# FFN tiles spread over the projection tiles, two x tiles outside uT's memory, and two steps of the next sequence behind the last residual addition

### What does this kernel compute?

```python
# x: [32, 2048, 1024]; 16 heads of 64; 8 experts with 64 hidden units
def attn(x):
    q, k, v = split_heads(x @ W_qkv.T)
    q, k = rope(q), rope(k)
    p = softmax(causal(q @ k.T / 8))
    return merge_heads(p @ v) @ W_o.T

def ffn(x):
    z = layernorm(x) * ln_g + ln_b
    z_bn = batchnorm(mean_over_sequence(z))
    probs = softmax(z_bn @ Wr + br)
    e = argmax(probs)                      # one expert for each sequence
    h = relu(z @ W_down[e] + b_down[e])
    return (h @ W_up[e] + b_up[e]) * max(probs)

x = x + attn(layernorm(x))
x = x + ffn(x)
```

### What does the change do?

The planner puts four Y tiles behind each seven P tiles (behind the second, fourth, sixth and seventh) in place of one behind each second P tile with the last two at the end. The x tiles 12 and 13 of the sequences 1 to 3 get two buffers xs of their own, in the memory of the even pairs' q and k, with semaphores of their own; they are loaded once the scores of the last even pair are done. The first uT copy of the next sequence waits for the normalisations up to tile 11 in place of 13. The second uT copy and the third normalised tile of the next sequence come directly behind the x1 addition of tile 15. GpSimd waits for the stores of xs and for the last normalisation before it writes the next sequence's first q and k.

```diff
     for n, r in enumerate(range(nqb, npair * nqb)):
         items.append(("P", r))
-        if n % 2 == 1:
-            items.append(("Y", n // 2))
-    items += [("Y", y) for y in range((npair - 1) * nqb // 2, 16)]
+        if n % 7 in (1, 3, 5, 6):
+            items.append(("Y", 4 * (n // 7) + (1, 3, 5, 6).index(n % 7)))
...
+    xs = [at(f"xs{i}", [128, D], F32, spare + 4096 * i) for i in range(2)]
...
-        return xu[t - 8] if t < 14 else xr[t - 14]
+        if t < 12:
+            return xu[t - 8]
+        return xs[t - 12] if t < 14 else xr[t - 14]
...
             if t == 0 and s1 > 0:
-                e.wait_ge(s_t, n - 2)
+                e.wait_ge(s_t, n - 4)
                 for i in range(8):
-                    e.wait_ge(s_su[i], 16 * (2 * s1 if i < 6 else s1))
+                    e.wait_ge(s_su[i], 16 * (2 * s1 if i < 4 else s1))
...
-                if t + 1 < NT:
+                if t + 1 < NT and (s == 0 or t > 0):
                     evac1(n + 1)
-                if t + 2 < NT:
+                if t + 2 < NT and (s == 0 or t > 0):
                     apply1(n + 2)
...
                 if s + 1 < BC and t == NT - 1:
                     evac1(n1)
                 x1add(s, t)
+                if s + 1 < BC and t == NT - 1:
+                    evac1(n1 + 1)
+                    apply1(n1 + 2)
                 stats2(s, t)
                 if t >= 1:
                     norm2(s, t - 1)
...
                 e.wait_ge(s_rtp, 2 * q + 1)
+                for i in range(2):
+                    e.wait_ge(s_ss[i], 16 * s)
+                e.wait_ge(s_t, s * NT)
...
-            elif t < 14:
+            elif 12 <= t < 14:
+                e.wait_ge(s_s, s * NS + (NPAIR - 1) * SPP)
+            elif t < 12:
                 e.wait_ge(*x1_stored(s, t - 8))
                 e.wait_ge(s_t, s * NT + t - 7)
```

More of the change, by code:

```diff
@@ L326, in build_program @@
     s_sr = [sem(f"xr_st{i}") for i in range(2)]
+    s_xs = [sem(f"xs_ld{i}") for i in range(2)]
+    s_ss = [sem(f"xs_st{i}") for i in range(2)]
     s_su = [sem(f"xu_st{i}") for i in range(8)]
@@ L351, in x_tile @@
             return xv[t - 8]
-        return xu[t - 8] if t < 14 else xr[t - 14]
+        if t < 12:
+            return xu[t - 8]
+        return xs[t - 12] if t < 14 else xr[t - 14]
     def x_loaded(s, t):
         if t < 8:
-            return s_xu[t], 16 * (2 * s + 1 if t < 6 else s + 1)
+            return s_xu[t], 16 * (2 * s + 1 if t < 4 else s + 1)
         if s == BC - 1:
             return s_xv[t - 8], 16
-        return (s_xu[t - 8], 16 * (2 * s + 2)) if t < 14 else (s_xr[t - 14], 16 * (9 * s + 1))
+        if 12 <= t < 14:
+            return s_xs[t - 12], 16 * (s + 1)
+        return (s_xu[t - 8], 16 * (2 * s + 2)) if t < 12 else (s_xr[t - 14], 16 * (9 * s + 1))
     def x1_stored(s, t):
         if t < 8:
-            return s_su[t], 16 * (2 * s + 1 if t < 6 else s + 1)
-        return (s_su[t - 8], 16 * (2 * s + 2)) if t < 14 else (s_sr[t - 14], 16 * (9 * s + 1))
+            return s_su[t], 16 * (2 * s + 1 if t < 4 else s + 1)
+        if 12 <= t < 14:
+            return s_ss[t - 12], 16 * (s + 1)
+        return (s_su[t - 8], 16 * (2 * s + 2)) if t < 12 else (s_sr[t - 14], 16 * (9 * s + 1))
     def y_loaded(q, t):
```

### What did one profiled run look like?

How to read it: one execution, slowest core, us unless ns; L and a number is a source line. 1 busy time by engine, 2 the same in 40 slices (tenths; PEclk the granted TensorE clock), 3 DMA queues, 4 the chain that set the end, 5 groups by cost and what they waited for, 6 DMA issues and landing times.

```text
span 2159.6 us, 72631 instructions; the slowest of 8 cores (2124.8 to 2159.6 us)
## 1 busy us (share of the span) xinstructions
PE 1987.0 (92%) x26600; PEld 1098.5 (51%) x26600; DVE 1129.4 (52%) x2128; ACT 1356.2 (63%) x1755; POOL 1209.3 (56%) x1300
## 2 busy tenths in 40 slices
PE   5999999998989999979899999997999999999885
PEld 3455555544545555544444555554454555555342
DVE  5544444378544544439644454452975454545384
ACT  2377777855367777765426777776442777777560
POOL 0467677644167767735225677764433776677260
PEclk9999999999999999999888999999999999999995
DMA  9110000467211212178411122116851221211804
GB/s 227 51 21 13 13 15 10 111 165 215 89 31 54 77 52 61 52 197 241 140 60 31 51 63 69 51 61 177 222 188 50 51 61 51 71 51 52 225 1 166
DMA packets 52734, 193.58 MB, mean 90 GB/s; under 512 B 6446, under 2 KB 6574, under 8 KB 52146
## 3 DMA queue, kind: packets, MB, share of 16 engines
q1 hardware_dynamic: 42482, 153.27, 20.6%
q0 software_dynamic: 9920, 35.68, 10.5%
HBM read 163.75 MB, written 58.72 MB: 103 GB/s over the span
## 4 chain that ended last, share of the span: by engine, by line
PE 73%; DVE 11%; issue 6%; DMA 5%; ACT 4%; POOL 1%; DVEq 0%; SPq 0%; ACTq 0%; POOLq 0%
PE ps L448 25%; PE ps L498 18%; PE ps L434 12%; PE ps L399 10%; ACT PT L766 4%; DVE xu L845 2%; PE ps L411 2%; DMA xu<-x 2%; DVE st6b L851 2%; DMA xr<-x_d 2%; PE ps L377 1%; DVE st6b L852 1%; PE ps L591 1%; DMA xa<-x 1%; DVE t L865 1%
## 5 line engine op out<-in xcount | busy, mean ns | idle before, releaser
L766 ACT ACTIVATE PT<-ps 128x1024 bf16<-128x1024 f32 (+3 forms) x1280 | 1094.3, 895 | 340.4 <-PE ps L434 319.4
L448 PE MATMUL ps<-PT,ones_b 64*64 64x512 bf16 (+3 forms) x5120 | 717.0, 354 | 30.3 <-DVE rb L827 23.8
L448 PE MATMUL ps<-PT,vsb 64*64 64x512 bf16 (+3 forms) x5120 | 716.7, 354 | 15.1 <-issue 4.2
L498 PE MATMUL ps<-uT,wqkb 64*64 64x512 bf16 x7168 | 483.3, 380 | 6.6 <-DVE t1b L818 5.5
L1052 POOL TENSOR_TENSOR qks<-qks,ropeB_s 128x512 f32<-128x512 f32 x256 | 329.5, 1287 | 222.4 <-DVE t1b L818 222.4
L448 PEld LDWEIGHTS ps<-PT,ones_b 64*64 64x64 bf16 x5120 | 318.3, 105 | 158.0 <-issue 103.7
L448 PEld LDWEIGHTS ps<-PT,vsb 64*64 64x64 bf16 x5120 | 318.1, 105 | 136.7 <-issue 81.5
L1068 POOL TENSOR_SCALAR_AFFINE_SELECT PT<-PT 128x256 bf16<-128x256 bf16 x512 | 205.7, 410 | 219.4 <-ACT PT L766 216.0
L826 DVE COPY nrm<-ps 128x512 f32<-128x512 f32 x128 | 88.5, 691 | 441.7 <-PE ps L448 425.6
L498 PEld LDWEIGHTS ps<-uT,wqkb 64*64 64x64 bf16 x7168 | 232.8, 107 | 141.7 <-issue 47.0
L434 PE MATMUL ps<-qk1q,qk1k 64*64 64x512 bf16 (+3 forms) x2560 | 245.8, 357 | 27.6 <-ACT PT L766 22.9
(11 more groups left out here) (100 smaller groups left out, 1905.1 us busy)
## 6 DMA issues: line engine op xcount, KB each, us to landing
xa<-x SPq DMA_DIRECT2D x64, 512.0 KB, 5.2
xu<-x SPq DMA_DIRECT2D x50, 512.0 KB, 19.6
xr<-x_d SPq DMA_DIRECT2D x48, 512.0 KB, 3.6
out<-xr SPq DMA_DIRECT2D x48, 512.0 KB, 2.8
x_d<-xu SPq DMA_DIRECT2D x42, 512.0 KB, 9.2
wqkb<-wqk POOLq DMA_DIRECT2D x32, 512.0 KB, 6.4
wvb<-wv POOLq DMA_DIRECT2D x16, 512.0 KB, 14.1
wob<-wo POOLq DMA_DIRECT2D x16, 512.0 KB, 16.5
```

The costliest lines, as they stand in the source:

```text
L448: ins = e.matmul(bank(4 + total)[64 * h:64 * h + 64, sg:512], ones_b[r, :] if total else vsb[r, v:v + 64], PT[I % NPT][r, 512 * h + sg:512 ...
L498: ins = e.matmul(bank(6 + w)[m:m + 64, :], wqk[P % 2][rr, col:col + 64], uT[rr, c * S + qb * 512:c * S + qb * 512 + 512], start=(x == 0), ...
L766: e.activation(dst, src, AF.Exp, bias=-CSHIFT, scale=0.125).then_inc(s_exp, 1)
```

### What were the times without the change?

| what | value |
|---|---|
| time, median of 3 runs | 2139.81 us (2138.69 to 2140.12) |
| profiled execution, span of the slowest core (core 2) | 2159.6 us |
| spans of all cores in it | 2124.8 to 2159.6 us |
| busy: PE (matmul) | 1987.0 us (92%) |
| busy: ACT, POOL, DVE | 1356.2, 1209.3, 1129.4 us |
| PE's waits for ACT's exponentials (L434) | 38.0 us in 78 |
| PE's waits for DVE's normalised tile (L377) | 30.1 us in 5, longest 16.7 |
| PE's waits for DVE's accumulator copies (L448) | 27.9 us in 18, longest 7.2 |
| PE's waits for DVE's uT copy (L399) | 6.7 us in 3, longest 2.3 |
| VectorE's waits for an xr load at the end of attention | 9.8, 9.3 and 10.0 us, one in each of sequences 2, 3 and 4 |

### What happened to the run time?

New time over old: 1.0176, so slower.

The changed kernel takes 2179.2 us (median of 4 executions: 2174.41, 2178.38, 2180.01 and 2322.39) against 2139.97 us. Some executions, among them 2322.39 us here and 2158.66 and 2158.95 us of the run with the handover alone, have one die at a lower granted clock and are left out of all comparisons. The ratio is then 1.0176, with a 95% interval of 1.016 to 1.0192: the change makes the kernel slower by 38 us. The profiled execution's slowest core is core 6, span 2176.8 us. Core 2, whose rows stand ahead of the prediction, had a granted clock of 0.83 in its third V stage, which took 111.2 us in place of 96.3.

The account below looks back on a forecast made before the run. It took TensorE to work without a break in steady attention (92% of the span), with gains only at attention's tail and the handovers: 2139.8 - 22.5 - 11 = 2106 us, range 2092 to 2124 us.

Parts of the forecast that it names:

- The step that failed: Steady attention stretch, TensorE 92% busy: the change only moves four short matmul groups of two FFN tiles, counted as nothing.
- The load of FFN tile 15: Tail of attention, sequences 2, 3 and 4: VectorE's 9.84 us wait goes, 7.5 us gained three times, 22.5 us.
- The handovers from one sequence to the next: Three handovers: earlier third normalised tile and shorter first uT copy wait gain 6 + 2.5 + 2.5 = 11 us.
- The strongest way to the other side: Inside attention: late FFN loads stop VectorE, three 9.84 us stops in each of three sequences, 2106 + 88 = 2194 us.
- my 3% for slower: Whole kernel: chance 0.03 that the change makes it slower by over 0.2%.

Follow-up runs that it names:

- the run with the handover alone: Changed kernel with the old order of FFN and projection tiles put back, x tiles, shorter uT wait and VectorE's handover order kept: 2121.6 and 2124.5 us.

### Why was the prediction wrong?

The prediction was 2106 us, the measured time 2179 us, and the sign is wrong. The main cause: the new order of FFN and projection tiles moved the projection matmuls away from the ends of the attention groups (a group is one pair of heads with one block of 512 queries). There they had covered VectorE's copies of the two accumulators, for which the next group's first product must wait. TensorE stands still there instead. In sequence 1, which runs no FFN tiles, the third to sixth pair of heads took 46.4, 47.8, 47.5 and 48.4 us in place of 43.8 to 44.0, with the same 744 matmuls each and 4.4 to 6.0 us of idle TensorE in place of 1.7. Over four sequences attention up to the last pair took 53 us more; TensorE's idle time in it grew by 58.6 us, all of it between a group's last product and the next group's first. With this order put alone into the kernel before, it took 2189.2 us. With another order, which also has all 16 FFN tiles between the projections but keeps projections at the ends of groups, the changed kernel took 2112.1 us.

Point by point:

- The step that failed: "the change only moves the four short matmul groups of two FFN tiles, which I count as nothing". The list of tiles is the input of a planner that places every projection matmul of attention. From step 77 of 320 on, where the fourth FFN tile now comes ahead of a projection, the projections stood at other steps. The profile had shown TensorE 92% busy, and I took that for a property of the steady stretch; it was one of the order. In place of nothing, the stretch cost 53 us. When one number of the planner was changed in the kernel before, so that three of the four ends of groups in most pairs lost their projections while order and handover stayed, the kernel took 2317.5 us.
- The load of FFN tile 15, for which VectorE stalled at the end of attention, 22.5 us expected from three stalls of 9.8 us: the stall is gone on every core, and in sequences 2 to 4 the last pair became 5.2, 5.1 and 6.1 us shorter, 16.4 us in all. But the last projection now ends 13 steps later, inside the last pair, and the load of the output weights goes out behind it. TensorE waited 14.3 us in four waits for these weights, and the last pair of sequence 1 became 3.1 us longer. That leaves about nothing of this term. It was also too large: with projections kept at the ends of groups and no wait for the weights, the changed kernel was 27.7 us below the kernel before, of which the handovers had 13, so about 14 us are left for this and all else. I had compared the last pair of sequence 1 with that of sequence 2, but not asked when the last projection would end.
- The handovers from one sequence to the next, 11 us expected as 6 + 2.5 + 2.5: the three V stages became 3.1, 7.0 and 3.1 us shorter, 13.2 us. With the order of tiles put back and the rest of the change kept, the kernel took 2121.6 and 2124.5 us, 15 to 18 us below the kernel before. This step held, somewhat undersized, also in that the second handover gives most.
- The strongest way to the other side was named as late FFN loads inside attention. In the changed kernel VectorE waited for no such load on any core. The time came out slower for another reason, which my 3% for slower did not count.

The sum: 53.0 us lost within the pairs and 14.2 us in front of the output projection, less 13.3 us in the last pairs, 13.2 us in the V stages and 2.4 us elsewhere, is 38.3 us, against 2179.2 - 2140.0 = 39.2 us measured.

The 53.0 us lost within the pairs are 58.6 us of idle time less 5.7 us of busy time (1184.0 us before, 1178.3 us in the changed kernel). The busy time has two parts that only an estimate separates. 232 fewer matmuls ran in this stretch, since projections moved into the last pair; before the change 24 projection matmuls took 1.49 us and 8 took 0.63 us, at which rate the 232 are worth 15 us. So the matmuls that stayed took about 10 us more, at a granted clock of 0.98 to 0.99 where it was 1.00. What stays open is why the clock was lower, and how much of the last pairs' gain was taken up again by the projections that moved there.

### What carries over to other kernels?

Where a planner or a loop places filler work by a list, a change of the list moves all of the filler, so compare the two plans before pricing the change: count here, for each point at which TensorE must wait for a copy of its accumulators, how much independent matmul work stands between. That an engine is 92% busy does not say that it will stay so; look at what covers each dependent step. And when a stall is removed by moving work forward, ask what then finishes last and which loads hang on it.

### What was not expected of the hardware?

Short idle times at the ends of groups went with slower matmuls. In the kernel whose planner leaves most ends of groups without projections (2317.5 us), TensorE had 12 waits of at most 2.5 us in four pairs of heads. Its granted clock there was 0.93 to 0.97 of the full 2.4 GHz, so for part of the stretch it was at its lower level of 1.2 GHz, and the same 744 matmuls of a pair took 43.2 to 44.8 us in place of 42.1 to 42.3. Of the 7 to 8 us that each of these pairs became longer, idle time is about 5.6 and slower matmuls 0.9 to 2.6. Over the whole run that kernel had a mean clock of 0.950 to 0.958 on all eight cores, against 0.976 to 0.982 in the kernel before. That the waits bring the clock down is my reading; the rows show only that the two go together.
